# Inverse Fourier transform in a fused layer: the even frequencies split once more

## What was changed

The even frequencies f = 0, 2, ... are ordered into those divisible by four and the others. Over output rows e and e + 256 the first kind has the same value and the second the opposite sign. Both kinds are formed for the first 256 rows alone, in the two halves of a bank ("inve"); ScalarE copies the second kind to SBUF (E1), and VectorE adds it for row block i or subtracts it for row block i + 2. The odd frequencies of the two row blocks share another bank ("invo"). The tables IH and IL become one tile per parity, with 256 columns for the even one. A tile still takes four banks.

```diff
+            f = np.concatenate([f[0::2], f[1::2]])          # for par == 0
...
+    INV_ROWS = (0, 2, 1, 3)
...
+        def inverse_banks(t):
+            for i in range(2):
+                m = NINV * t + 2 * i + 1
+                bank_use(("inve", 2 * t + i), v_ex, m + 1)
+                bank_use(("invo", 2 * t + i), v_y, 2 * m + 2)
...
             def inverse_out(t):                              # VectorE
                 for i in range(NINV):
                     m = NINV * t + i
-                    b = halves(bank("inv", m))
-                    vector.wait_ge(p_inv, m + 1)
+                    even = halves(bank("inve", 2 * t + i // 2))
+                    odd = halves(bank("invo", 2 * t + i // 2))
+                    rows = INV_ROWS[i]
+                    vector.wait_ge(p_inv, NINV * t + 2 * (i // 2) + 1)
                     if m > 0:
                         vector.wait_ge(v_y, 2 * m)
+                    if m >= 2:
+                        vector.wait_ge(d_part[i % 2], 16 * (m // 2))
+                    vector.wait_ge(a_ex, 2 * t + i // 2 + 1)
                     vector.tensor_tensor(
-                        XE[:], XT[t % 3][:, i::4], b[:, 0].unsqueeze(1).to_broadcast([128, 2, TA]), ALU.add,
+                        YB[i % 2][:, 0], even[:, 0], E1[:, i // 2], ALU.add if i % 2 == 0 else ALU.subtract,
+                    ).then_inc(v_ex, 1)
+                    vector.wait_ge(v_ex, m + 1)
+                    vector.tensor_tensor(
+                        XE[:], XT[t % 3][:, rows::4], YB[i % 2][:, 0].unsqueeze(1).to_broadcast([128, 2, TA]), ALU.add,
                     ).then_inc(v_xe, 1)
                     vector.wait_ge(v_xe, m + 1)
-                    if m >= 2:
-                        vector.wait_ge(d_part[i % 2], 16 * (m // 2))
-                    vector.tensor_tensor(YB[i % 2][:, 0], XE[:, 0], b[:, 1], ALU.add).then_inc(v_y, 1)
-                    vector.tensor_tensor(YB[i % 2][:, 1], XE[:, 1], b[:, 1], ALU.subtract).then_inc(v_y, 1)
+                    vector.wait_ge(p_inv, NINV * t + 2 * (i // 2) + 2)
+                    vector.tensor_tensor(YB[i % 2][:, 0], XE[:, 0], odd[:, i % 2], ALU.add).then_inc(v_y, 1)
+                    vector.tensor_tensor(YB[i % 2][:, 1], XE[:, 1], odd[:, i % 2], ALU.subtract).then_inc(v_y, 1)
...
-                vector.tensor_tensor(IL[:, i], IST[i][:], IH[:, i], ALU.subtract).then_inc(v_il, 1)
+                vector.tensor_tensor(
+                    IL[i][:], IST[i][:, :, 0:256 * (i + 1)], IH[i][:], ALU.subtract,
+                ).then_inc(v_il, 1)
...
+            def even_copy(t):                                # ScalarE, for t - 1 behind spectrum_high(t, 0)
+                for i in range(2):
+                    even = halves(bank("inve", 2 * t + i))
+                    scalar.wait_ge(p_inv, NINV * t + 2 * i + 1)
+                    if t > 0:
+                        scalar.wait_ge(v_ex, NINV * (t - 1) + 2 * i + 2)
+                    scalar.copy(E1[:, i], even[:, 1]).then_inc(a_ex, 1)
...
             def inverse(t):                                  # TensorE
-                for i in range(NINV):
-                    b = halves(take_bank("inv", NINV * t + i))
-                    for par in range(2):
-                        rows = (2 * par, 2 * par + 1, 4 + 2 * par, 5 + 2 * par)
-                        for k, (inv, sp) in enumerate(((IH, LH), (IL, LH), (IH, LL))):
-                            for j in range(4):
-                                mm = tensor.matmul(
-                                    b[:, par], inv[:, par, j, i * 128:(i + 1) * 128], sp[:, rows[j]],
-                                    start=(k == 0 and j == 0), stop=(k == 2 and j == 3))
-                    mm.then_inc(p_inv, 1)
+                def rows_of(dst, par, rows, i):
+                    n = len(rows)
+                    for k, (inv, sp) in enumerate(((IH, LH), (IL, LH), (IH, LL))):
+                        for j, (table, row) in enumerate(rows):
+                            mm = tensor.matmul(
+                                dst, inv[par][:, table, i * 128:(i + 1) * 128], sp[:, row],
+                                start=(k == 0 and j == 0), stop=(k == 2 and j == n - 1))
+                    return mm
+
+                for i in range(2):
+                    b = halves(take_bank("inve", 2 * t + i))
+                    rows_of(b[:, 0], 0, ((0, 0), (2, 4)), i)
+                    rows_of(b[:, 1], 0, ((1, 1), (3, 5)), i).then_inc(p_inv, 1)
+                    b = halves(take_bank("invo", 2 * t + i))
+                    odd = tuple(enumerate((2, 3, 6, 7)))
+                    rows_of(b[:, 0], 1, odd, i)
+                    rows_of(b[:, 1], 1, odd, i + 2).then_inc(p_inv, 1)
```

More of the change, by code:

```diff
@@ L109, in _dft_constants @@
         f = 2 * np.arange(256) + par
+        if par == 0:
+            f = np.concatenate([f[0::2], f[1::2]])
         ang = 2 * np.pi * np.outer(e, f) / N
@@ L183, in build_nc @@
     XT = [at(f"XT{i}", o * K1, [128, KC, TA], F32) for i, o in enumerate((120, 192, 112))]
-    IH = at("IH", 128 * K1, [128, 2, 4, 512], BF16)
-    IL = at("IL", 136 * K1, [128, 2, 4, 512], BF16)
+    IH = [at(f"IH{i}", (128 + 2 * i) * K1, [128, 4, 256 * (i + 1)], BF16) for i in range(2)]
+    IL = [at(f"IL{i}", (136 + 2 * i) * K1, [128, 4, 256 * (i + 1)], BF16) for i in range(2)]
+    E1 = at("E1", 134 * K1, [128, 2, TA], F32)
     LH = at("LH", 144 * K1, [128, KC, TA], BF16)
@@ L310, in build_nc @@
         p_inv = sem("p_inv")
+        a_ex = sem("a_ex")
+        v_ex = sem("v_ex")
         v_xe = sem("v_xe")
@@ L365, in build_nc @@
                 if c == 0 and t > 0:
-                    for i in range(NINV):
-                        bank_use(("inv", NINV * (t - 1) + i), v_y, 2 * (NINV * (t - 1) + i) + 2)
+                    inverse_banks(t - 1)
                 if c == 1 and t + 1 < NT_A:
                     bank_use(("st", t + 1), v_var, t + 2)
-        for i in range(NINV):
-            m = NINV * (NT_A - 1) + i
-            bank_use(("inv", m), v_y, 2 * m + 2)
+        inverse_banks(NT_A - 1)
         attention_banks = {u % 8: freed[u] for u in range(len(freed) - 8, len(freed))}
@@ L627, in store_part @@
                     sync.dma_start(
-                        out=part_scr.rearrange("(h c p) t -> c p h t", h=2, p=128)[i][:, :, t * TA:(t + 1) * TA],
+                        out=part_scr.rearrange("(h c p) t -> c p h t", h=2, p=128)[INV_ROWS[i]][:, :, t * TA:(t + 1) * TA],
                         in_=YB[i % 2][:],
@@ L1276, in _ @@
                 scalar.wait_ge(d_ist[i], 16)
-                scalar.copy(IH[:, i], IST[i][:]).then_inc(a_ih, 1)
+                scalar.copy(IH[i][:], IST[i][:, :, 0:256 * (i + 1)]).then_inc(a_ih, 1)
             for t in range(NT_A):
@@ L1281, in _ @@
                 spectrum_high(t, 0)
+                if t > 0:
+                    even_copy(t - 1)
                 if t + 1 < NT_A:
@@ L1296, in _ @@
                 spectrum_high(t, 3)
+            even_copy(NT_A - 1)
             scalar.wait_ge(d_scl, 16 * 5)
```

## The computation

```python
xn = layernorm(x)                                   # x: 8 x 2048 x 1024, float32
q, k, v = xn @ Wq.T, xn @ Wk.T, xn @ Wv.T           # 1024 x 1024 each
mem = cumsum(fft(k) * fft(v), over the sequence)    # fft along the 1024 features
attn = ifft(mem * conj(fft(q))).real
h = silu(xn @ w1.T * s1) * (xn @ w2.T * s2)         # 1024 -> 4096, ternary weights
h = gelu(h @ h1.T * sh1); h = gelu(h @ h2.T * sh2)  # 4096 -> 4096
y = x + attn + h @ w3.T * s3                        # 4096 -> 1024
```

## Where the time went without the edit

| what | value |
|---|---|
| time, median of 3 runs | 5234.24 us (5230.06 to 5838.82) |
| profiled execution: time / span of its slowest core | 5235.13 / 5233.6 us |
| TensorE matmul (PE) busy | 5139.7 us, 98% |
| VectorE (DVE) busy | 2463.0 us, 47% |
| ScalarE (ACT) busy | 1074.6 us, 21% |
| GpSimd (POOL) busy | 1230.3 us, 24% |
| span of the tiles with inverse transforms | about 172 to 783 us |
| mean busy in one tile, 484 to 558 us: PE / DVE / ACT | 74.00 / 37.59 / 16.77 us of 74.00 |

### Its profile

How to read it: one execution, slowest core, us unless ns; L and a number is a source line. 1 busy time by engine, 2 the same in 40 slices (tenths; PEclk the granted TensorE clock), 3 DMA queues, 4 the chain that set the end, 5 groups by cost and what they waited for, 6 DMA issues and landing times.

```text
span 5233.6 us, 96927 instructions; the slowest of 8 cores (5212.3 to 5233.6 us)
## 1 busy us (share of the span) xinstructions
PE 5139.7 (98%) x40675; PEld 4002.9 (76%) x40800; DVE 2463.0 (47%) x2977; ACT 1074.6 (21%) x1321; POOL 1230.3 (24%) x440
## 2 busy tenths in 40 slices
PE   8899999999999999999999999999999999999999
PEld 3688884444444468578888888888888888888888
DVE  6454442345444531046556412475565114666753
ACT  3222211233223211011211311112211211122121
POOL 0211100011111101026337100263362001633630
PEclk9999999999999999999999999999999999999999
DMA  6971112588888874244444544544445445444444
GB/s 154 142 117 41 40 57 99 162 267 267 275 252 271 268 233 154 101 150 154 153 148 152 170 145 157 175 154 151 149 153 170 143 157 177 154 149 150 154 154 146
DMA packets 187230, 845.19 MB, mean 161 GB/s; under 512 B 15024, under 2 KB 74416, under 8 KB 108208
## 3 DMA queue, kind: packets, MB, share of 16 engines
q1 hardware_dynamic: 156656, 704.76, 40.0%
q0 software_dynamic: 30144, 134.23, 11.1%
HBM read 729.88 MB, written 159.38 MB: 170 GB/s over the span
## 4 chain that ended last, share of the span: by engine, by line
PE 83%; DMA 8%; DVE 4%; ACT 2%; issue 2%; POOL 0%; DVEq 0%; SPq 0%; ACTq 0%; POOLq 0%
PE ps L1575 59%; PE ps L1443 9%; PE ps L1533 6%; PE ps L1509 4%; DMA HRAW<-h1c 3%; PE ps L1554 2%; DVE MADE L1070 2%; PE ps L1457 2%; DMA HRAW<-h2c 1%; DMA hmix<-MADE 1%; ACT CHUNK L1312 1%; DMA w1b<-w1c 1%; ACT REG L1380 1%; DMA XT<-x_ds 1%; DMA y<-STG 1%
## 5 line engine op out<-in xcount | busy, mean ns | idle before, releaser
L1575 PE MATMUL ps<-HL,SLAB 128*128 128x256 bf16 x29184 | 3195.6, 273 | 19.8 <-DVE STG L1139 11.0
L1575 PEld LDWEIGHTS ps<-HL,SLAB 128*128 128x128 bf16 x29184 | 2859.4, 98 | 356.0 <-issue 21.0
L1123 DVE TENSOR_TENSOR REG<-REG,ps 128x1024 f32<-128x1024 f32 x720 | 839.8, 1215 | 660.0 <-PE ps L1575 658.7
L858 POOL TENSOR_TENSOR TMP<-REG 128x2048 f32<-128x2048 f32 x126 | 572.7, 4545 | 2133.9 <-DVE HL L1090 1403.2
L1361 ACT CAST HL<-TMP 128x2048 bf16<-128x2048 f32 x126 | 239.0, 1897 | 1447.7 <-PE ps L1575 1129.7
L1533 PE MATMUL ps<-ACTH,CHUNK 128*128 128x512 bf16 x2007 | 521.7, 380 | 10.2 <-ACT CHUNK L1312 7.9
L1533 PE MATMUL ps<-ACTL,CHUNK 128*128 128x512 bf16 x2007 | 520.9, 380 | 2.2
L1090 DVE TENSOR_TENSOR HL<-TMP,HL 128x2048 bf16<-128x2048 f32 x126 | 369.6, 2933 | 231.7 <-ACT HL L1361 231.7
L858 POOL TENSOR_TENSOR TMP<-TMP,REG 128x2048 f32<-128x2048 f32 x90 | 446.8, 4965 | 12.9
L1533 PEld LDWEIGHTS ps<-ACTH,CHUNK 128*128 128x128 bf16 x2048 | 200.4, 98 | 251.6 <-issue 11.6
L1533 PEld LDWEIGHTS ps<-ACTL,CHUNK 128*128 128x128 bf16 x2048 | 200.6, 98 | 242.5 <-issue 1.6
(11 more groups left out here) (136 smaller groups left out, 2763.2 us busy)
## 6 DMA issues: line engine op xcount, KB each, us to landing
SLAB<-hmix SPq DMA_DIRECT2D x312, 1024.0 KB, 5.0
hmix<-MADE POOLq DMA_DIRECT2D x64, 1280.0 KB, 13.9
HRAW<-h1c SPq DMA_DIRECT2D x64, 1024.0 KB, 9.5
HRAW<-h2c SPq DMA_DIRECT2D x64, 1024.0 KB, 9.6
SLAB<-w3b SPq DMA_DIRECT2D x56, 1024.0 KB, 4.8
SLAB<-w1b SPq DMA_DIRECT2D x55, 1024.0 KB, 4.9
SLAB<-w2b SPq DMA_DIRECT2D x55, 1024.0 KB, 4.8
hmix<-CHUNK POOLq DMA_DIRECT2D x96, 256.0 KB, 14.0
```

Of the source, the lines that this page charges most:

```text
L858: gpsimd.tensor_tensor(TMP[m % 2][:], a, REG[st.src][:, b], ALU.add if sg > 0 else ALU.subtract,).then_inc(g_sum, 1)
L1123: vector.tensor_tensor(blk, blk, pair(g, h), ALU.add if sg > 0 else ALU.subtract,).then_inc(v_out, 1)
L1575: mm = tensor.matmul(dst, SLAB[buf][:, o, kc, :], HL[st.use % 3][:, k, kc], start=(k == 0 and kc == 0), stop=(k == 1 and kc == KC - 1))
```

## On the chip

Change in run time: -0.42%.

| | before | after |
|---|---|---|
| median of 8 executions of each, us | 5360.39 (5230.06 to 6017.75) | 5324.81 (5210.87 to 5948.09) |
| ratio of the comparable executions | | 0.9958, 95% interval 0.9941 to 0.9976 |
| span by core in the profiled execution, us | 5212.3 to 5233.6 | 5190.9 to 5210.1 |

In half of the executions of each kernel the time is hundreds of us longer (in those after the change the cores of one die show a granted clock of 0.856 to 0.949 instead of 0.99), which is why the medians lie so high and why the ratio leaves those executions out. The others took 5230.06, 5231.56, 5234.24 and 5236.04 us before, 5210.87, 5210.91, 5211.16 and 5211.68 us after: 5232.9 against 5211.0 us by their medians, 21.9 us less.

A forecast was written before the change was run, and what follows sets the result against it. The prediction took TensorE to bound the stage in which the change acts. It summed 5234 - 21 (matmuls) - 1 (inverse table) + 1 (later stages) = 5213 us, between 5203 and 5230 us.

The forecast's parts named there:

- TensorE bounds the stage of the inverse transforms: Inverse-transform tiles: one inverse of 10.48 us per tile, the next 74.2 us later, with nothing but TensorE in between.
- 24 matmuls less are 2.62 us per tile, 21 us in all: Inverse transform: 72 matmuls per tile, not 96, saving 2.62 us per tile, 21 us for eight tiles.
- The smaller inverse table may give 1 us more: Ahead of the first tile: copy and subtraction (1.91 and 2.29 us), halved for the even half, may give another 1 us.
- VectorE's four operations and ScalarE's two copies are off the path: Per tile, after the inverse: 1.7 us added on VectorE, two copies of some 0.37 us on ScalarE, none on TensorE's path.
- The way to slower that the prediction named: Ahead of TensorE's next bank: VectorE, ScalarE and YB-store delays, eight times 5.9 us, 47 against 21 saved; 5260 us, within 2%.
- A us may be lost in the later stages: Later stages, chain through the loads of h1c: should move forward as a whole, a few us may be lost; 1 us added.
- The predicted time, 5213 us: Whole kernel: 5213 us, a gain of 0.4%; chance of staying within 2% given as 0.97.
- the base of 5234 us: Whole kernel before the change: 5234 us, the starting time from which the sum took its savings.

## Afterwards

### Why the difference came out as predicted, and the time did not

The cause of the measured outcome: the inverse transform has 72 matmuls per tile instead of 96, on an engine that has no idle time in these tiles. It took 10.48 us per tile and takes 7.86; eight tiles save 21.0 us of the 21.9 us by which the kernel became faster (5232.9 to 5211.0 us where the clock was undisturbed, ratio 0.9958 with interval 0.9941 to 0.9976). With only those matmuls put back into the changed kernel, the inverse took 10.48 us again and the kernel 1.0006 of the time before the change (interval 0.9995 to 1.0018): this is shown, not argued.

Point by point:

- *TensorE bounds the stage of the inverse transforms.* Right. From 270 to 700 us it is busy at every moment in the changed kernel too, and the tile shrank from 74.22 to 71.61 us, by all that was taken away.
- *24 matmuls less are 2.62 us per tile, 21 us in all.* Right, to the digit that the trace gives. One matmul of 256 columns took 109 ns before and after, so the shorter sequences of six into one half of a bank, instead of twelve, cost nothing.
- *The smaller inverse table may give 1 us more.* TensorE's wait for it fell from 7.7 to 6.5 us, and with the even half prepared twice it was 8.3 us, so the wait does follow this work. That the us reaches the end of the kernel is not shown: with the even half prepared twice the kernel took 5208.35 us, no more than the changed kernel's 5211.
- *VectorE's four operations and ScalarE's two copies are off the path.* Right. They take 423 and 373 ns each, near the 422 and 366 ns assumed. VectorE's block behind the inverse grew from 8.1 to 10.5 us, more than the four operations, and its 2.34 us of slack ahead of the next products are gone. But TensorE wants the inverse's banks only after several more projections: without the added operations the kernel ran at 0.9962 of the time before, the same within the intervals, and with each made five times over, in a block of 18.6 us, the tile stayed at 71.61 us in all but the first, where TensorE waited 1.3 to 2.0 us. The way to slower that the prediction named, 5.9 us per tile held back from TensorE, does not exist here.
- *A us may be lost in the later stages.* No loss was seen. In the profile after, TensorE was busy for the whole of 770 to 1875 us (the gate and the hidden layers of the first 512 tokens); the 11 us by which this part was longer in the profile before are core 2's own, as six of the other cores took the same 1105 us as after the change.
- *The predicted time, 5213 us.* The step that failed is the first number of the sum, the base of 5234 us. It was the median of three executions, one of which had taken 5838.82 us; that one was in the table and was not counted, neither in the base nor in the range. Over eight executions the same kernel has a median of 5360.39 us, 126 us above that base, and the changed kernel one of 5324.81 us, outside 5203 to 5230 us. The terms taken from the base held: where the granted clock was 0.99 on all cores, the time fell by 21.9 us, to 5211.0. In the long executions after the change one die was granted 0.856 to 0.949; what lowers it was not tried, and that cause stays open.

The remaining 0.9 us of the 21.9 lie within the interval of the ratio, some 9 us to either side, and are put down to nothing.

### What to carry to other kernels

On an engine without idle time, work taken away is worth its own length: count the instructions and multiply by the pitch of the row (here 24 x 109 ns x 8 tiles). Work added to another engine is judged not by its share of busy time, nor by whether that engine's slack is used up, but by when the bounding engine next wants what is delayed; here a block that grew from 8 to 10.5 us cost nothing, and one of 18.6 us cost TensorE at most 2 us once, in the first tile. And a forecast of a median has to say of which executions: where the times shown hold one far from the others, forecast the ratio and the base apart.

### What was not expected of the hardware

The addition XE = XT + even part has the same shape before and after, but its second operand came from PSUM before and comes from SBUF now. All its 32 executions, before and then after (duration ns min/median/max):

```profile
L985 DVE TENSOR_TENSOR XE<-XT,ps x32: 680/687/690, 274.2 to 782.8; 128x512 f32<-128x512 f32 x32
```

```profile
L1007 DVE TENSOR_TENSOR XE<-XT,YB x32: 692/693/2123, 280.7 to 774.3; 128x512 f32<-128x512 f32 x32
```

The median is the same within 6 ns, the longest three times as long. The one of 1.71 us in the timeline above, from 641.15 to 642.86 us, overlaps this operation of GpSimd:

```profile
639.95 2.35 POOL L816 TENSOR_TENSOR XF<-XF 128x1024 f32<-128x1024 f32 x1 [51.08 <-ACT XF L1208]
```

GpSimd's ends at 642.30 us, and 0.56 us later VectorE's does, as if it had begun its work only then. The executions on all eight cores of the changed kernel bear this out: the 176 that met no GpSimd operation took 691 to 694 ns, the 80 that overlapped one 693 to 2125 ns, 1704 by their median. Where the operand came from PSUM, overlap made no difference: with the added operations left out, 80 of 256 executions overlapped a GpSimd operation and took 686 to 690 ns, and in the kernel before 120 did and took 686 to 689 ns. The effect itself was there before the change, at another operation whose operands both lie in SBUF (EF<-SS,Q, L965): 681 to 687 ns without overlap, up to 3176 ns with it.

The Trainium skill ("SBUF — State Buffer", "SBUF: two separate sides") says that a VectorE operation with two SBUF inputs and a GpSimd operation that reads SBUF exclude each other for a whole instruction. These traces agree, with 1.71 us instead of 0.69, but no run here took GpSimd's work away, and GpSimd's spans in the profile are rough.

This meeting is part of why VectorE's block grew by more than its four added operations, and it cost no time, since the block is off TensorE's path.
